# High halves of the edge features in a PSUM bank, and layer one of the edge network on two banks

## What was changed

ScalarE writes the high halves of all features (128 partitions: 64 radial, and 32 spherical twice) to a PSUM bank, and copies the two parts that TensorE reads as high halves to SBUF. VectorE makes the low halves in two subtracts of 512 columns, each with one operand in that bank. The high and low halves of the spherical features change places in `xsplit`. One or two banks go to the high halves, so that layer one has two banks in both sweeps; its chunks 2 and 3 are issued behind chunks 0 and 1 of layer two.

```diff
@@ tiles and banks
-        xraw = sb("xraw", [RAD, 3, 2, GE])
+        xraw = sb("xraw", [P, 3, GE])
...
-        hid1_ps, hid2_ps = bank[0:4], bank[0:3]
+        hid_ps = bank[0:2]
+        hi1_ps, hi2_ps = bank[2:4], bank[2:3]
@@ load_features (SyncE)
                     sp.wait_ge(mlp.s_lo, (m - mlp.ring).tick + 1)
-                sp.dma_start(xraw[:, k, 0, :], rad_t[:, ds(edge, GE)]).then_inc(mlp.s_x[k], 16)
-                for j in range(2):
-                    sp.dma_start(xraw[j * SPH:(j + 1) * SPH, k, 1, :], sph_t[:, ds(edge, GE)]).then_inc(mlp.s_x[k], 16)
+                    sp.wait_ge(mlp.s_top, (m - mlp.ring).tick + 1)
+                sp.dma_start(xraw[0:RAD, k, :], rad_t[:, ds(edge, GE)]).then_inc(mlp.s_x[k], 16)
+                for j in (2, 3):
+                    sp.dma_start(xraw[j * SPH:(j + 1) * SPH, k, :], sph_t[:, ds(edge, GE)]).then_inc(mlp.s_x[k], 16)
@@ split_hi, silu (ScalarE)
-                act.activation(xsplit[0:RAD, s.slot(2), :, :], xraw[:, k, :, :], ACT.Copy).then_inc(mlp.s_hi, 1)
+                hi_ps = hi1_ps if mlp is mlp1 else hi2_ps
+                if not s.before(len(hi_ps)):
+                    act.wait_ge(mlp.s_lo, (s - len(hi_ps)).tick + 1)
+                act.activation(hi_ps[s.slot(len(hi_ps))][:, :].bitcast(F32R), xraw[:, k, :], ACT.Copy).then_inc(mlp.s_hi, 1)
+                act.activation(xsplit[0:RAD, s.slot(2), 0, :], xraw[0:RAD, k, :], ACT.Copy)
+                act.activation(xsplit[RAD:P, s.slot(2), 1, :], xraw[RAD:P, k, :], ACT.Copy).then_inc(mlp.s_top, 1)
...
-                    act.activation(hid[:, s.slot(2), c, :], hid_ps[s.sub(4, c, 4 * s.total).slot(len(hid_ps))][:, :], ACT.Silu,
+                    act.activation(hid[:, s.slot(2), c, :], hid_ps[c % 2][:, :], ACT.Silu,
@@ layer1 (TensorE)
                 if 0 in chunks:
+                    pe.wait_ge(mlp.s_top, s.tick + 1)
                     pe.wait_ge(mlp.s_lo, s.tick + 1)
                 for c in chunks:
-                    if not s.before(1) or c >= k:
-                        pe.wait_ge(mlp.s_silu, s.tick * 4 + c + 1 - k)
-                    to = hid_ps[s.sub(4, c, 4 * s.total).slot(k)][:, :]
+                    if not s.before(1) or c >= 2:
+                        pe.wait_ge(mlp.s_silu, s.tick * 4 + c - 1)
+                    to = hid_ps[c % 2][:, :]
@@ sweep1 (TensorE)
                     count_batch(s, 0)
-                    layer1(s + 1, mlp1)
+                    layer1(s + 1, mlp1, range(2))
                     count_batch(s, 1)
+                layer2(s, mlp1, w1_ps[0], range(2))
+                if dense:
+                    layer1(s + 1, mlp1, range(2, 4))
                 if s.c % SPAN == SPAN - 1:
                     pe.wait_ge(s_acc1, s.tick)
                     sum_span(s.span(SPANS) - 1, s.sub(2 * TILES, 0, DENSE).tick)
-                layer2(s, mlp1, w1_ps[0])
+                layer2(s, mlp1, w1_ps[0], range(2, 4))
@@ mlp_group, second sweep (TensorE)
-                    layer1(m + 1, mlp2, range(3))
+                    layer1(m + 1, mlp2, range(2))
...
-                layer2(m, mlp2, w_ps, range(1))
+                layer2(m, mlp2, w_ps, range(2))
                 if not m.is_last():
-                    layer1(m + 1, mlp2, range(3, 4))
-                layer2(m, mlp2, w_ps, range(1, 4))
+                    layer1(m + 1, mlp2, range(2, 4))
+                layer2(m, mlp2, w_ps, range(2, 4))
@@ split_lo (VectorE)
                 dve.wait_ge(mlp.s_hi, s.tick + 1)
-                dve.tensor_tensor(xsplit[RAD:P, s.slot(2), :, :], xraw[:, s.slot(mlp.ring), :, :],
-                                  xsplit[0:RAD, s.slot(2), :, :].bitcast(F32), ALU.subtract).then_inc(mlp.s_lo, 1)
+                k, hi_ps = s.slot(mlp.ring), hi1_ps if mlp is mlp1 else hi2_ps
+                hi = hi_ps[s.slot(len(hi_ps))]
+                dve.tensor_tensor(xsplit[RAD:P, s.slot(2), 0, :], xraw[0:RAD, k, :], hi[0:RAD, :], ALU.subtract)
+                dve.tensor_tensor(xsplit[0:RAD, s.slot(2), 1, :], xraw[RAD:P, k, :], hi[RAD:P, :],
+                                  ALU.subtract).then_inc(mlp.s_lo, 1)
```

More of the change, by code:

```diff
@@ L101, in __init__ @@
         self.s_hi = sem(f"s_hi_{w}")
+        self.s_top = sem(f"s_top_{w}")
         self.s_lo = sem(f"s_lo_{w}")
@@ L747, in split_hi @@
                     act.wait_ge(mlp.s_l1, ((s - 2).tick + 1) * 4)
-                act.activation(xsplit[0:RAD, s.slot(2), :, :], xraw[:, k, :, :], ACT.Copy).then_inc(mlp.s_hi, 1)
+                hi_ps = hi1_ps if mlp is mlp1 else hi2_ps
[4 more added lines that the diff above has]
+                act.activation(xsplit[RAD:P, s.slot(2), 1, :], xraw[RAD:P, k, :], ACT.Copy).then_inc(mlp.s_top, 1)
             def silu(s, mlp):
-                hid_ps = hid1_ps if mlp is mlp1 else hid2_ps
                 for c in range(4):
@@ L892, in layer1 @@
             def layer1(s, mlp, chunks=range(4)):
-                b, hid_ps = s.slot(2), hid1_ps if mlp is mlp1 else hid2_ps
-                k = len(hid_ps)
+                b = s.slot(2)
                 if 0 in chunks:
+                    pe.wait_ge(mlp.s_top, s.tick + 1)
                     pe.wait_ge(mlp.s_lo, s.tick + 1)
                 for c in chunks:
-                    if not s.before(1) or c >= k:
-                        pe.wait_ge(mlp.s_silu, s.tick * 4 + c + 1 - k)
-                    to = hid_ps[s.sub(4, c, 4 * s.total).slot(k)][:, :]
+                    if not s.before(1) or c >= 2:
+                        pe.wait_ge(mlp.s_silu, s.tick * 4 + c - 1)
+                    to = hid_ps[c % 2][:, :]
                     m, cols = c // 2, slice((c % 2) * P, (c % 2) * P + P)
```

## The program it belongs to

```python
def _mlp(x, w0, b0, w1, b1):                       # w0: 64 or 32 x 256, w1: 256 x 128
    return silu(x @ w0 + b0) @ w1 + b1

x = layernorm(x + segment_sum(norm[:, None] * (x @ weight)[src], dst) + bias)      # layer one of the graph

w_ij = _mlp(edge_attr_64, rad_w0, rad_b0, rad_w1, rad_b1) + _mlp(edge_attr_32, sph_w0, sph_b0, sph_w1, sph_b1)
q, k, v = (x @ wq)[dst], (x @ wk)[src], (x @ wv)[src]                              # 8 heads of 16
alpha = (q * w_ij * k).sum(-1) / sqrt(16) * edge_weight[:, None]
x = layernorm(x + segment_sum(alpha[..., None] * v, dst) / 16)                     # layer two
```

## Baseline

| | before |
|---|---|
| median of 3 runs | 2599.36 us |
| profiled execution, its own time | 2605.98 us |
| profiled execution, its span | 2604.1 us |
| mean granted TensorE clock | 0.845 |
| busy: TensorE (matmul) | 2008.4 us, 77% |
| busy: VectorE | 1360.1 us, 52% |
| busy: ScalarE | 826.6 us, 32% |
| busy: GpSimd | 1286.1 us, 49% |
| second sweep, 1100 to 2500 us: TensorE busy | 1082.83 of 1400 us |

### One profiled run, no edit

One profiled execution on the slowest core, in us unless ns is written; L12 is line 12 of the kernel. 1 busy time (PEld: TensorE's weight loads), 2 busy tenths in 40 slices (PEclk: granted clock), 3 DMA queues, 4 the chain that ended last, 5 costly groups with the idle time before them and its releaser, 6 DMA issues.

```text
span 2604.1 us, 44899 instructions
## 1 busy us (share of the span) xinstructions
PE 2008.4 (77%) x13180; PEld 1742.9 (67%) x13180; DVE 1360.1 (52%) x3257; ACT 826.6 (32%) x1190; POOL 1286.1 (49%) x1282
## 2 busy tenths in 40 slices
PE   8678787878888738778687777877778777787776
PEld 8666666767777627667576666766667666666665
DVE  7755455545545425555464555555445455454556
ACT  0033233323224423323232333333233233233333
POOL 6255555555555244544555545455445444444541
PEclk9988888888878868988887888889788788888888
DMA  2122222222222253443443443434344344333442
GB/s 68 36 76 75 69 77 70 75 70 78 68 68 73 68 156 111 122 118 113 120 117 113 115 115 113 117 116 119 110 115 124 106 116 115 112 110 110 128 117 58
DMA packets 176026, 257.45 MB, mean 99 GB/s; under 512 B 79932, under 2 KB 90998, under 8 KB 175808
## 3 DMA queue, kind: packets, MB, share of 16 engines
q0 software_dynamic: 51840, 132.72, 18.0%
q1 hardware_dynamic: 124096, 123.74, 16.4%
HBM read 233.73 MB, written 22.58 MB: 98 GB/s over the span
## 4 chain that ended last, share of the span: by engine, by line
PE 54%; another core or an unknown queue 21%; issue 11%; DVE 7%; ACT 3%; DVEq 2%; SPq 1%; DMA 1%; ACTq 0%
PE bank L915 24%; PE bank L902 8%; PE bank L1050 5%; PE bank L950 3%; PE bank L872 3%; PE bank L904 3%; PE bank L932 2%; PE bank L911 2%; DVE count L1282 2%; ACT hid L756 2%; PE bank L943 1%; PE bank L1040 1%; DVE key_hot L1270 1%; DVE xsplit L1250 1%
## 5 line engine op out<-in xcount | busy, mean ns | idle before, releaser
L697 POOL DMA_INDIRECT arena<-kv_d,idx x808 | 820.9, 1016 | 825.4 <-DMA idx<-in_src_idx 563.5
L915 PEld LDWEIGHTS bank<-w,hid 128*128 128x128 f32 x6464 | 884.7, 217 | 87.6 <-issue 59.7
L915 PE MATMUL bank<-w,hid 128*128 128x128 f32 x6464 | 924.7, 304 | 23.2 <-issue 22.7
L756 ACT ACTIVATE hid<-bank,b 128x512 f32<-128x512 f32 x808 | 512.3, 686 | 1122.9 <-remote 600.5
L902 PE MATMUL bank<-xsplit,w_hi 128*128 128x512 f32 x808 | 408.0, 517 | 301.7 <-ACT hid L756 212.3
L697 POOL DMA_INDIRECT arena<-xs_d,idx x408 | 408.1, 1000 | 339.9 <-PE bank L932 190.1
L902 PEld LDWEIGHTS bank<-xsplit,w_hi 128*128 128x128 f32 x808 | 186.8, 231 | 351.0 <-ACT hid L756 223.7
L1436 DVE TENSOR_TENSOR late<-late,bank 128x512 f32<-128x512 f32 x151 | 103.3, 684 | 473.6 <-remote 252.8
L1282 DVE TENSOR_TENSOR count<-count,bank 128x200 f32 x400 | 144.7, 362 | 292.5 <-remote 141.7
L1050 PE MATMUL bank<-onehot,late 128*128 128x42 f32 x1616 | 222.0, 285 | 54.4 <-issue 53.1
L1250 DVE TENSOR_TENSOR xsplit<-xraw,xsplit 64x1024 fp32r<-64x1024 f32 x202 | 246.6, 1221 | 32.1 <-ACT xsplit L748 19.9
(11 more groups left out here) (138 smaller groups left out, 1495.9 us busy)
## 6 DMA issues: line engine op xcount, KB each, us to landing
xraw<-in_rad_t SPq DMA_DIRECT2D x202, 128.0 KB
xraw<-in_sph_t SPq DMA_DIRECT2D x404, 64.0 KB
late<-relrow_d SPq DMA_DIRECT2D x101, 256.0 KB
w_d<-w_sb SPq DMA_DIRECT2D x51, 256.0 KB
w_sb<-w_d SPq DMA_DIRECT2D x51, 256.0 KB
arena<-kv_d,idx POOLq DMA_INDIRECT x808
arena<-xs_d,idx POOLq DMA_INDIRECT x408
qwin<-q_d SPq DMA_DIRECT2D x101, 31.5 KB
```

What stands on the lines that cost most here:

```text
L697: pool.indirect_dma_start(gath[:, k, t * width:(t + 1) * width], None, table, bass.IndirectOffsetOnAxis(ap=idx[:, pair.slot(4), j * TILES ...
L756: act.activation(hid[:, s.slot(2), c, :], hid_ps[s.sub(4, c, 4 * s.total).slot(len(hid_ps))][:, :], ACT.Silu, bias=b0[:, c:c + 1]).then_in ...
L915: mm = pe.matmul(w_ps[:, t * D:(t + 1) * D], hid[:, b, c, t * P:(t + 1) * P], w1[:, c, :], start=False, stop=(c == 3), skip_group_check=True)
```

## A guess before measuring

The prediction took TensorE, busy for 77% of the span, as the tight engine. About 12 us gained at its silu waits against 13 us of delayed silus summed to zero, giving 2600 us, within 2550 to 2660 us.

## Timing with the edit

Slower: a run takes 2.1% more time than it did.

| | before | after |
|---|---|---|
| median of all runs | 2593.47 us (10 runs, 2570.52 to 2617.57) | 2644.41 us (10 runs, 2623.8 to 2659.7) |
| ratio, 95% interval | | 1.0206, 1.016 to 1.0252 |
| profiled execution, its own time | 2605.98 us | 2639.06 us |
| profiled execution, its span | 2604.1 us | 2637.2 us |
| mean granted TensorE clock | 0.845 | 0.830 |

Ratios and intervals are formed from means over the fast runs, so they differ by up to 0.5% from the quotients of the medians beside them. The change makes the kernel 2% slower, some 50 us. The profiled execution of before was at the slow end of its runs, so its trace shows 33 us of them.

What follows compares the result with a forecast made beforehand.

Steps and rivals of the forecast that it cites:

- the likeliest case: Whole kernel: time within 1% of before, given a chance of 0.45.
- VectorE's two subtracts add 0.06 to 0.14 us a group: VectorE's low halves: two 512-column subtracts at 680 ns replace one of 1221 ns, off the path.
- the new order gains about 0.3 us at each of TensorE's waits for silu: Layer two's edge sweep: eight more matmuls before each of 38 silu waits, 12 us gained in all.
- ScalarE's added copies lie in its idle time: ScalarE, busy for 32%: three copies add about 0.65 us to each of 202 groups, 130 us, nearly all hidden.
- The 13 us: Longer copies and ScalarE's wait for VectorE's previous subtract delay silus: 0.65 us in one group of ten.
- The rival: ScalarE's stalls before silu lengthen by a third, 60 us, to 2660 us; slower by over 1% had chance 0.28.
- the gather issue is no longer held up by the subtract: GpSimd's gather issue beside a subtract: the 1.96 us, against 0.95 us otherwise, should go; counted as nothing.
- The sum, zero: Whole kernel: 12 us gained at silu waits against 13 us of delayed silus, taken as no change.

## Looking back

### Why the prediction missed the direction of the likeliest case

The forecast was 2600 us and no change; the kernel took 2644.41 us, 2.06% more than before, inside the stated range but beyond its likeliest case. That the range held is partly luck: the terms that were added up missed both large effects, which have opposite signs. The main cause of the outcome is that VectorE's one subtract of 64x1024 became two instructions: put into a kernel that otherwise has the new order alone, that edit took it from 2596.2 to 2679.08 us on the same chip, 3.2%. VectorE's busy time rose by only 8.0 us there, from 1360.8 to 1368.8 us, against 82.9 us of the kernel's, so it is not their time in sum; and with the features on 128 partitions, no bank, and the second subtract shortened, so that VectorE was busy for 1352.7 us, the kernel still took 2683.36 us. How the second subtract costs its time is open.

- **Step that failed: that VectorE's two subtracts add 0.06 to 0.14 us a group and lie off the path, so cost nothing.** The durations were nearly right (681 and 690 ns for one of 1221 ns, so 0.15 us more). But the step priced the instruction by its own time on an engine that is busy for 52% and left out what the split does to the others. In the same pair of kernels, the new order with one subtract and with two, GpSimd's mean gather issue fell from 1022 to 987 ns, the first sweep grew by 16.4 us and the second by 41.9 us; in the second, TensorE was busy for 18.7 us more with the same matmuls, at a granted clock of 0.84 for 0.85, and idle for 23.3 us more. TensorE's short pauses at the sums of gathered rows in the first sweep rose from 54.2 to 88.2 us, but that is no mark of the second subtract: the kernel before had 77.1 us of them with one subtract, and the change with its two subtracts reading SBUF had 58.5 us.
- **That the new order gains about 0.3 us at each of TensorE's waits for silu, 12 us in all: the order does gain, but not there.** The order and the two banks alone took 0.9912 (0.9858 to 0.9966) and, on another chip, 0.9819 (0.9743 to 0.9895) of before, 23 and 47 us by the median of before, 2593.47 us. But in the trace of the second of these, TensorE waited for silu for 183.1 us in 60 waits between 1200 and 2500 us, against 181.6 us in 38 waits before: no gain in total. So the mechanism isn't borne out, the right sign was luck, and where the order gains its time is open. In the whole change that wait is shorter, 144.6 us, so it isn't the order alone that shortens it.
- **That ScalarE's added copies lie in its idle time: held.** Three copies for one, with all else as before, took 0.9984 (0.9885 to 1.0083). The 13 us that were set against the order for them and for ScalarE's wait for VectorE don't show: without the bank and that wait the kernel took 1.0229 of before, with them 1.0236.
- **The rival, that ScalarE's third more instructions lengthen its stalls, to 2660 us: its time was near by luck, its cause wrong.** The same number of added ScalarE instructions, in the run of the last point, cost nothing.
- **That the gather issue is no longer held up by the subtract, which is worth nothing: the first half held, the second is open.** Beside a subtract it took 0.95 us, not 1.96 us, and its mean fell from 1016 to 979 ns. No run shows a gain from it; whether it is a loss is open.
- **The sum, zero:** it should have been about 1 to 2% gained by the order, and 3% lost by the second subtract. The rest of the change (layout on 128 partitions, copies, bank) is left with the difference between the order with two subtracts, 1.0122 (1.0056 to 1.0188), and the whole, 1.0206 (1.016 to 1.0252); these come from different groups of runs and their intervals overlap, so it isn't settled whether the rest costs anything.

What stays open is why a second instruction costs 3%. Two explanations were looked at, and neither is shown. One: a gather issue waits for a VectorE instruction with two SBUF operands, the long one spaced the gathers out, and the shorter ones let GpSimd issue them closer together (issues of its table reads in the second sweep ran up to 1.96 us with one subtract, up to 1.46 us with two); while gathers follow each other every 1.25 us, TensorE is seen to run a matmul only about every 0.7 us and VectorE to sit for over 10 us. But the kernel before has such stretches too, and pauses ahead of layer two's matmuls come up with the new order already (26.8 us with one subtract, 34.6 and 63.0 us in two executions of the whole change). Against it also speaks that with VectorE's operands in a bank, which frees GpSimd further (979 against 996 ns), the whole change was not measurably slower (1.0236, 1.0129 to 1.0343) than with them in SBUF (1.0171, 1.0075 to 1.0266). The other: VectorE's instruction stream itself, longer by one in each group of each loop. ScalarE's, longer by two a group, cost nothing, but that is another engine; and a transfer of instructions is not what the traces show: the DMA queues of that kind moved 90 packets with one subtract and 91 with two, and none between 1220 and 2480 us, in most of the second sweep. The run that tells them apart, one whole subtract and one tiny VectorE instruction beside it, was not made.

### What to carry to other kernels

An edit that only cuts an instruction of a half-idle engine in two is not free by that: time it alone, and don't go by the engine's busy time. A row that differs between two traces marks a cause only if it is absent from the kernels without the edit: pauses of 54.2 and 88.2 us looked like one here, until the kernel before turned out to have 77.1 us. When a change has several parts with opposite signs, build the promising one alone: here the order and the two banks without the new split were 1 to 2% faster than the kernel before, and the whole was 2% slower. Less idle time of TensorE isn't a gain by itself either: in the second sweep it fell by 18 us with the change, while the busy time of the same matmuls rose by 42 us at a lower clock.

### What the runs showed of the hardware that was not expected

- A gather issue of GpSimd that begins while VectorE subtracts two SBUF tiles took 1.96 us; beside the subtract with one operand in a bank it took 0.95 us. Relieving that wait brought no time that could be measured (1.0236 of before, against 1.0171 with both operands in SBUF).
- TensorE, VectorE and ScalarE have stretches in which they pause with no instruction named as the cause. In one, with gathers issued back to back, TensorE ran 16 matmuls in 10 us and VectorE sat for 11.58 us. In another, in the kernel before, ScalarE sat for 14.18 us ahead of four silus, though TensorE had ended the matmuls of the first two of them 9 us earlier. The Trainium skill (Runtime: NRT & Kernel Launch, Instruction fetch mechanics) says that each engine streams its instructions in blocks through a DMA queue of its own, and that this is mostly hidden. The traces give no sign that these pauses are that: both lie between 1220 and 2480 us, where the queues of the kind "instruction" moved no packet.
- The same program differs by 2% between groups of runs: the kernel before had medians of 2590.75, 2593.47, 2642.25 and 2648.95 us in four groups, three of which are on record as on three different chips. Each chip was used once, so the chip and the moment aren't told apart.
